# The lead-in of a fused attention and expert kernel: roots of chunk 0 alone, beta's product moved, a third-order root step, idle products on TensorE

**Trace summary.** How to read it: one execution, slowest core, us unless ns; L and a number is a source line. 1 busy time by engine, 2 the same in 40 slices (tenths; PEclk the granted TensorE clock), 3 DMA queues, 4 the chain that set the end, 5 groups by cost and what they waited for, 6 DMA issues and landing times.

```text
span 1055.9 us, 19017 instructions
## 1 busy us (share of the span) xinstructions
PE 935.8 (89%) x7515; PEld 305.3 (29%) x7515; DVE 409.4 (39%) x1300; ACT 982.7 (93%) x809; POOL 101.5 (10%) x145
## 2 busy tenths in 40 slices
PE   3898999998899989998999988899999989999595
PEld 3222322222222212221222222133222322233595
DVE  7465354632244215330434213233422233232764
ACT  1899999899999999999999999999999999999574
POOL 2000000001000000100010000201021100311333
PEclk8899999899999999999999999999999999999888
DMA  5200000000000000000200000200000000900131
GB/s 131 63 2 2 1 1 2 1 1 21 2 6 17 1 1 1 21 1 1 85 22 1 2 1 1 61 9 16 8 27 7 4 4 1 251 22 7 41 86 28
DMA packets 30936, 25.29 MB, mean 24 GB/s; under 512 B 8169, under 2 KB 28270, under 8 KB 30848
## 3 DMA queue, kind: packets, MB, share of 16 engines
q1 hardware_dynamic: 27632, 17.62, 6.3%
q0 software_dynamic: 2784, 6.33, 1.8%
q10 hardware_dynamic: 432, 0.13, 0.0%
HBM read 12.33 MB, written 12.20 MB: 23 GB/s over the span
## 4 chain that ended last, share of the span: by engine, by line
ACT 38%; issue 28%; PE 27%; DVE 6%; POOL 0%; ACTq 0%; DVEq 0%; POOLq 0%
ACT ring L614 36%; PE psum L1624 13%; PE psum L1606 5%; PE psum L1680 2%; PE psum L1689 2%; PE psum L1438 1%; DVE ft L951 1%; ACT work L625 1%; PE psum L1580 0%; PE psum L1450 0%; PE psum L1476 0%; DVE work L756 0%; PE psum L1542 0%; PE psum L1570 0%; DVE nt_a L702 0%
## 5 line engine op out<-in xcount | busy, mean ns | idle before, releaser
L614 ACT ACTIVATE ring<-psum 128x1536 f32<-128x1536 f32 (+1 forms) x683 | 927.1, 1615 | 15.1 <-PE psum L1606 14.9
L1624 PE MATMUL psum<-ring,vw 128*32 128x512 f32 x4096 | 549.9, 609 | 21.9 <-DVE ft L951 16.6
L1606 PE MATMUL psum<-qm,kw 32*128 32x512 f16 x2048 | 268.6, 387 | 58.0 <-ACT ring L614 55.8
L1606 PEld LDWEIGHTS psum<-qm,kw 32*128 32x128 f16 x2048 | 66.4, 91 | 516.6 <-ACT ring L614 489.7
L1624 PEld LDWEIGHTS psum<-ring,vw 128*32 128x32 f32 x4096 | 81.9, 108 | 141.3 <-issue 129.7
L951 DVE SCALAR_TENSOR_TENSOR ft<-psum,own_rows,ft 128x512 f32<-128x512 f32 x40 | 30.0, 750 | 164.6 <-PE psum L1624 164.5
L515 POOL DMA_INDIRECT out_dram<-fo,fr x39 | 38.1, 977 | 288.3 <-DVE fo L1118 274.9
L522 POOL COPY rows<-tok_i 128x4 int32<-128x4 int32 x8 | 1.5, 193 | 637.7 <-DVE slot_i L1042 637.7
L1105 DVE COPY work<-psum 128x128 f32<-128x128 f32 x18 | 5.3, 292 | 83.5 <-PE psum L1574 83.4
L1125 DVE TENSOR_TENSOR work<-psum,work 128x512 f32<-128x512 f32 x16 | 11.1, 692 | 58.9 <-PE psum L1580 58.9
L526 POOL DMA_INDIRECT slot_rows<-rows,slot_i x32 | 31.9, 998 | 9.8 <-issue 7.3
(11 more groups left out here) (199 smaller groups left out, 661.3 us busy)
## 6 DMA issues: line engine op xcount, KB each, us to landing
slot_rows<-pad_rows SPq DMA_DIRECT2D x8, 645.0 KB, 9.5
fr<-slot_rows SPq DMA_DIRECT2D x39, 129.0 KB, 2.1
xres<-in_L_attn_x_dram SPq DMA_DIRECT2D x8, 256.0 KB, 4.7
experts<-in_L_ffn_w_dram SPq DMA_DIRECT2D x8, 256.0 KB, 3.2
kw<-in_L_ffn_w_dram SPq DMA_DIRECT2D x8, 256.0 KB, 4.3
out_dram<-fo,fr POOLq DMA_INDIRECT x39, 2.3
experts<-in_L_ffn_b_dram SPq DMA_DIRECT2D x32, 0.5 KB, 2.5
experts<-in_L_ffn_b_dram SPq DMA_DIRECT2D x8, 64.0 KB, 3.1
```

Source lines behind the costliest of these rows:

```text
L614: act.activation(ring[:, r0:r0 + n, :], psum[:, b0:b0 + n, :], ACT.Sigmoid, scale=SHARP / SPLIT ** 2, bias=-SHARP * THRESHOLD).then_inc(si ...
L1606: last = pe.matmul(psum[:, u % BUFS * UNIT + t % UNIT, :], kw[rows_j, at:at + P], qm[rows_j, s % Q_SLOTS, g, :], start=True, stop=True, ti ...
L1624: last = pe.matmul(acc[QR * j:QR * (j + 1), :], vw[:, at:at + QR], ring[:, slot_of[q * HG + j], :], start=(q in block_of), stop=(q + 1 in ...
```

**Starting point.**

| | before |
|---|---|
| median of the runs | 1056.17 us |
| the profiled execution: its own time / its span | 1057.68 / 1055.9 us |
| ScalarE busy, and its sigmoids (line 614) | 982.7 us (93%), 927.1 us |
| TensorE busy (products) | 935.8 us (89%) |
| VectorE busy | 409.4 us (39%) |
| mean granted TensorE clock | 0.978 |

**Computes.**

```python
x  = x + attn(layernorm(x), ...)          # 16 heads of 8, two batches of 2048 tokens
# in attn:
x_norm = (x - mu) * rsqrt(var + LN_EPS) * gamma + beta
q = l2_normalize(heads(x_norm @ w_q)); k = l2_normalize(heads(x_norm @ w_k)); v = heads(x @ w_v)
resonance = 0.5 + 0.5 * tanh((q @ k.T - 0.27) * 15.0)
gate_q = 0.25 + 0.75 * sigmoid(q @ g_q);  gate_k = 0.25 + 0.75 * sigmoid(k @ g_k)
out = ((resonance * gate_q[..., :, None] * gate_k[..., None, :]) @ v) @ w_o + b_o
x  = x + moe(layernorm(x), ...)           # 8 experts, one per token
```

**Patch.** VectorE computes the roots of chunk 0 alone in the lead-in, and chunk 1's moments and roots around chunk 1's centring. Beta has a semaphore of its own, and its product stands ahead of the projections in TensorE's queue. The second and third Newton steps of every root become one third-order step. TensorE runs 5, 2 and 28 products of the identity with itself into a bank that holds nothing yet, at three places of its queue.

```diff
+CUBIC = 0.375 ** 0.5
-        L_X1T, L_QK0, L_QK1, L_BETA, L_GDOT, L_V, L_K0, L_K1, L_Q0, L_Q1 = range(1, 11)
+        L_X1T, L_BETA, L_QK0, L_QK1, L_GDOT, L_V, L_K0, L_K1, L_Q0, L_Q1 = range(1, 11)
-            sp.dma_start(bet[:], beta.rearrange("(p a) -> p a", a=1)).then_inc(loaded_beta, 16)
+            sp.dma_start(bet[:], beta.rearrange("(p a) -> p a", a=1)).then_inc(loaded_bet, 16)
-            pool.wait_ge(loaded_beta, 16 * 3)
+            pool.wait_ge(loaded_beta, 16 * 2)
...
                 link(dve.tensor_scalar(y.bitcast(I32), t.bitcast(I32), -1.0, float(RSQRT_SEED), ALU.mult, ALU.add))
-                for _ in range(3):
-                    link(dve.scalar_tensor_tensor(t, y, -0.5, y, ALU.mult, ALU.mult))
-                    link(dve.tensor_tensor(u, t, a, ALU.mult))
-                    link(dve.scalar_tensor_tensor(y, u, 1.5, y, ALU.add, ALU.mult))
+                link(dve.scalar_tensor_tensor(t, y, -0.5, y, ALU.mult, ALU.mult))
+                link(dve.tensor_tensor(u, t, a, ALU.mult))
+                link(dve.scalar_tensor_tensor(y, u, 1.5, y, ALU.add, ALU.mult))
+
+                link(dve.scalar_tensor_tensor(t, y, CUBIC, y, ALU.mult, ALU.mult))
+                link(dve.tensor_tensor(u, t, a, ALU.mult))
+                link(dve.scalar_tensor_tensor(t, u, -1.25 / CUBIC, u, ALU.add, ALU.mult))
+                link(dve.scalar_tensor_tensor(y, t, 1.875, y, ALU.add, ALU.mult))
...
-            dve.wait_ge(loaded_beta, 16 * 3)
+            dve.wait_ge(loaded_bet, 16)
             dve.tensor_scalar(bet_rep[:], ones[:], bet[:], None, ALU.mult).then_inc(beta_made, 1)
-            dve.wait_ge(loaded_x[1], 16)
-            moments(tokens(1, 2), TPC, 2 * TPC)
-            factors(0, 2 * TPC)
+            factors(0, TPC)
...
             finish_gate_of_first()
+            dve.wait_ge(loaded_x[1], 16)
+            moments(tokens(1, 2), TPC, 2 * TPC)
             front(1)
+            factors(TPC, 2 * TPC)
             take_turned_tokens(1)
...
+            def spin(n):
+
+                for _ in range(n):
+                    pe.matmul(psum[:, 5, 0:P], ident[:], ident[:], start=True, stop=True)
+
+            spin(5)
             pe.wait_ge(x1_ready, 1)
             turn_tokens(psum[:, 0, :], x1).then_inc(lead_full, 1)
+            pe.wait_ge(beta_made, 1)
+            pe.matmul(psum[:, 4, 0:2 * D], bet_rep[:], wqk.rearrange("p a d -> p (a d)"),
+                      start=True, stop=True).then_inc(lead_full, 1)
+            spin(2)
             pe.wait_ge(weights_made, 1)
             pe.wait_ge(lead_x1t, 1)
             make_qk(psum[:, 1, :], x1t, 0).then_inc(lead_full, 1)
             make_qk(psum[:, 2, :], x1t, 1).then_inc(lead_full, 1)
-            pe.wait_ge(beta_made, 1)
-            pe.matmul(psum[:, 4, 0:2 * D], bet_rep[:], wqk.rearrange("p a d -> p (a d)"),
-                      start=True, stop=True).then_inc(lead_full, 1)
             pe.wait_ge(gate_weights_made, 1)
             make_gdot(misc, x1t).then_inc(lead_full, 1)
             pe.wait_ge(loaded_v, 16)
             make_v(acc, x1t).then_inc(lead_full, 1)
+            spin(28)
             pe.wait_ge(ks_ready, 1)
             turn_keys(psum[:, 3, :], 0).then_inc(lead_full, 1)
```

More of the change, by code:

```diff
@@ L307, in build @@
         loaded_qk = sem("loaded_qk")
+        loaded_bet = sem("loaded_bet")
         loaded_beta = sem("loaded_beta")
```

**Forecast.** ScalarE's sigmoids bound the main loop, so only their start and first gaps could change; gains of 1.8 + 0.6 + 0.5 + 0.5 + 0.3 = 3.7 us gave 1052.6 us, range 1050.4 to 1055.0.

**After the run.** Change in run time: -0.7%.

The kernel with the change takes 1049.66 us (median of four runs, 1048.76 to 1050.68); beside it the kernel before took 1056.12 us. The ratio is 0.993, with a 95% interval of 0.9905 to 0.9955. The forecast was 1052.6 us, with 1050.4 to 1055.0 as its range: the direction came out, and the gain of about 6.5 us is more than the sum of 3.7 us that the forecast came to.

What follows compares the result with a forecast made beforehand.

Steps and rivals of the forecast that it cites:

- five terms: Whole kernel: gains of 1.8 + 0.6 + 0.5 + 0.5 + 0.3 = 3.7 us.
- 0.9 us for all roots: Head norms of chunk 0 gain 0.6 us, later chunks' shorter roots perhaps 0.3 us.
- VectorE's take of chunk 0's projections: Lead-in: four projections run from 8.9 to about 11.3 us, second take ends near 12.2 instead of 14.87 us.
- The gate product and the reductions behind it: Lead-in, behind the take: they leave 1.8 us of the take's earlier end.
- The roots of the head norms: Lead-in, chunk 0: two linked steps of 0.32 us fewer, 0.6 us gained.
- The idle products hold the clock: Lead-in, during head norms: 28 products take 8 us; query transposes and first scores run faster, 0.5 us gained.
- The way to slower that the forecast named: Lead-in: clock falls anyway, 28 products take 13 us, loop starts 3 us late: 1059 us; chance of slower 0.07.
- At the loop's start: First rounds: faster clock returns about 1.8 us, chunk 1's statistics before its centring cost 1.3 us; net 0.5 us gained.
- Later chunks' shorter roots: Chunks after chunk 0: shorter roots give perhaps 0.3 us.

**Why the forecast was right in direction and too small.**

The forecast was 1052.6 us, a gain of 3.7 us in five terms, which are taken one by one below. (Taken off the 1056.17 us of before, 3.7 us give 1052.5 us; the 0.1 us decides nothing.) The time is 1049.66 us beside 1056.12 us, a gain of 6.5 us (ratio 0.993, 0.9905 to 0.9955), more than the range allowed.

The gain has two main causes. The chain ahead of the first sigmoid got shorter, by the new order of work and by the shorter roots; and behind it the shorter roots of chunks 1, 2 and the last one cut waits of ScalarE's train of sigmoids and what follows it, which carries every gain to the end. The parts were run by themselves. With the third-order roots alone the kernel took 1054.08 us beside 1057.08 us: 3.0 us less, where the forecast had 0.9 us for all roots (its trace gives 2.9 us, and 1.3 us more from a stretch of faster clock). With the new order alone it took 1055.58 us beside 1057.62 us: 2.0 us less. So by these runs the roots are most of what the forecast missed. With both and no idle products it took 1051.27 us beside 1057.08 us: 5.8 us less (ratio 0.9947, 0.9933 to 0.9962). The 0.8 us beyond the two parts isn't taken apart; in that kernel's trace the projections took 2.59 us, with the new order alone 3.47 us.

The change was traced twice, and so was the kernel before. A lead, below, is how much earlier an instruction of ScalarE starts than the same one in the first trace of before. Step by step:

- *VectorE's take of chunk 0's projections waits for beta's product and the roots; without that it ends near 12.2 instead of 14.87 us.* Right in the outcome: it ended at 12.45 us in one trace of the change and at 12.05 us in the other. With the new order alone the first half of the take still followed right behind the last root step (10.57 us), and the slow projections set its end.
- *The gate product and the reductions behind it leave 1.8 us of that.* Mis-sized, and no row stood behind it: they took next to nothing away. The gate product was ready when the take ended, and the head norms' reductions began at 12.68 instead of 15.16 us, 2.5 us earlier in the first trace. So the lead-in as a whole gained 3.56 and 3.95 us in the two traces, where 2.9 us were forecast.
- *The roots of the head norms (of q and k in chunk 0) lose two linked steps, 0.6 us.* Right: from the first Newton step to the scaling of the heads it took 2.29 us (14.90 to 17.19 us) instead of 2.93 us (17.39 to 20.32 us), 0.64 us less. With the roots alone the first sigmoid started 0.77 us earlier.
- *The idle products hold the clock, so the transposes and the first scores run faster: 0.5 us.* The mechanism is right, its worth isn't shown. With them the clock stood at 1.00 (2.4 GHz) between 20 and 23 us, where it was 0.50 (1.2 GHz) in before and in the change without them, and the 16 query transposes took 1.07 instead of 1.89 us. But the two idle products in front of the projections put these off by 0.65 us; without any of them the first sigmoid started at 24.76 us, against 24.85 and 24.46 us with them. The way to slower that the forecast named, 28 products of 13 us that hold the keys back, didn't arise: they took 6.42 us (8 us were forecast at speed, from the products with the value weights), and TensorE waited 0.78 us for the keys after them.
- *At the loop's start the faster clock returns 1.8 us and chunk 1's statistics cost 1.3 us: net 0.5 us.* Not what the first trace shows: there the lead shrank by 0.5 us from the first to the seventh sigmoid. The clock fell at 27.2 us, after stretches in which TensorE had little to do (0.83 us of work from 23 to 25 us, 1.03 us from 25 to 27 us), and rose at 34.0 us. With seven more idle products in that stretch it stayed up, the seventh sigmoid came at 34.82 instead of 36.60 us, and the lead grew by 1.4 us. In the change's second trace the clock was low from 26.4 to 29.8 us only, and the lead grew by 1.0 us. So in the change this term was -0.5 us once and +1.0 us once, by how long the clock was low, which the forecast didn't ask; that its 0.5 us lies between is luck.
- *Later chunks' shorter roots give perhaps 0.3 us.* This is the step that failed: it took these roots as nearly hidden, without a row for it, and they gave about 2 us. TensorE waits in order for the keys and gates of chunks 1 and 2, which need these roots, and ScalarE waits behind it or for the gates themselves; two steps of 0.33 us are saved each time. The lead grew by 0.66 and 0.65 us at these two waits in the second trace of the change, and by the same with the roots alone. The root of the last chunk's second layer norm, which ScalarE waits for with nothing else to do, gave 0.4 us more. Between chunk 2 and the last chunk the lead grew by 0.1 us only: there the roots are hidden, as the forecast had it for all.

The waits stood in the trace of before: ScalarE's timeline, at chunk 1, chunk 2 and the last chunk.

```profile
63.61 25.66 ACT L614 ACTIVATE ring<-psum 128x1536 f32<-128x1536 f32 x19 [0.96 <-PE psum L1606]
...
99.20 0.31 ACT L598 ACTIVATE gsum<-gsum 128x128 f32<-128x128 f32 x1 [1.03 <-DVE gsum L778]
...
985.53 1.65 ACT L672 ACTIVATE rows<-rows,mean_rs,rs 128x128 f32<-128x128 f32 x4 [2.64 <-DVE mean_rs L986]
```

With the new order alone, which keeps the three Newton steps, the waits are as before:

```profile
60.47 25.65 ACT L616 ACTIVATE ring<-psum 128x1536 f32<-128x1536 f32 x19 [0.96 <-PE psum L1614]
...
96.07 0.31 ACT L600 ACTIVATE gsum<-gsum 128x128 f32<-128x128 f32 x1 [1.03 <-DVE gsum L780]
...
982.61 1.65 ACT L674 ACTIVATE rows<-rows,mean_rs,rs 128x128 f32<-128x128 f32 x4 [2.63 <-DVE mean_rs L986]
```

In the change, second trace, they are shorter:

```profile
57.98 25.66 ACT L616 ACTIVATE ring<-psum 128x1536 f32<-128x1536 f32 x19 [0.75 <-PE psum L1621]
...
92.92 0.31 ACT L600 ACTIVATE gsum<-gsum 128x128 f32<-128x128 f32 x1 [0.38 <-DVE gsum L784]
...
978.74 1.65 ACT L674 ACTIVATE rows<-rows,mean_rs,rs 128x128 f32<-128x128 f32 x4 [2.25 <-DVE mean_rs L990]
```

At chunk 1 the 0.66 us are spread over several short waits, of which this row is one; TensorE's wait for the keys there fell from 0.92 to 0.40 us. With the new order alone the lead is 3.14 us at the first of these rows and 3.13 us behind the second (100.10 against 96.97 us): without the shorter roots nothing is gained between them.

What the first trace of the change showed beside this, no fall of the clock at 190 and 531 us and 2.8 us gained there, isn't a steady effect of the change. Its second trace had both falls, at 183 and 525 us, and the same span of 1048.9 us. Set against before with the same falls, it leads by 3.95 us at the first sigmoid, 6.28 us by 100 us and 6.97 us at the end, and gains nothing at the falls (6.40 us ahead of both and behind both).

The Trainium skill ("TensorE: Matmul & The Clock Gate", Part 1) says that the window in which the chip watches TensorE is free-running and doesn't restart with the kernel. The two traces of the change agree: the same program, once with both falls and once with none. The two traces of before, whose falls lie within 0.2 us of each other, would by themselves have suggested otherwise: two traces that look alike don't yet show what every execution does.

What stays open: the worth of the idle products. The change and the change without them differ by 0.3 us in span, and their ratios to before (0.993 and 0.9947) have overlapping intervals. Nor is it settled whether they make falls in the loop rarer: all five traces of kernels without idle products have both falls, the three of kernels with them have none, both, and one. Not separated either is what beta's product, chunk 0's roots alone and chunk 1's later statistics each bring in the new order. Also open is why the clock rose early in the lead-in without them in one kernel (projections 2.59 us) and not in another that differs only in the roots (3.47 us); each has one trace.

**What to carry to other kernels.**

When a helper is used in many places, a shorter version of it is worth what the waits behind each place show, not only the place that the change is about: look through the bottleneck engine's waits for those that the helper ends. Two traces that differ by a clock fall don't yet say whose fall it is; profile the changed kernel a second time before its absence is counted as gain, and compare traces with the same falls, instruction by instruction. Idle products for the clock can take time from what stands behind them in the queue (0.65 us here): put them only where the engine waits anyway.

**What the runs showed of the hardware.**

Ahead of its first fall the granted clock in these rows says little. In before the row of 8 to 10 us says 1.00, while the four projections took 3.75 us there:

```profile
core 0: us, PE busy (x) PEld busy (x) DVE busy (x) ACT busy (x) POOL busy (x), PEclk, DMA share, GB/s
8.00:10.00 2.00, 1.58 (x4) 1.35 (x5) 1.40 (x8) 0.27 (x1) 1.44 (x4) 1.00 0.97 234
```

In the second trace of the change they took 2.04 us, with the DMA engines no less busy (share 1.08) and the same 1.00, and in the loop two of them take 1.13 us. The Trainium skill ("TensorE: Matmul & The Clock Gate", Part 1) warns that the trace's clock events can be unreliable; this case agrees, and the duration of a known product was the better gauge.

The same gap ahead of a product of TensorE, 1.71 us from 188.7 us on in before and from 184.2 us on in the first trace of the change, ended at the low clock in one (0.50; the product took 1.94 us) and at the high one in the other (1.00; 1.06 us). The price of one fall, read from ScalarE's train as the difference between these two traces, was 1.7 us at the first place and 1.1 us at the second.
